# Squared sums on VectorE, channel sums as one matmul with a column of ones, and the gate of the SE layer at other steps

## The chip, the cores and the metric

The kernel runs on one core of a Trainium2 chip. The metric is the device time of one execution in microseconds; the time before is the median of three runs.

## The reference, cut to what matters

```
x = x + conv(gn(x))          # conv: three 768x768 channel products with layer norms and gelus between
x = x + se(gn(x))            # se: x * hardsigmoid(mean over pixels @ W.T + b)

h = gelu(layernorm(h @ W1.T + b1) * g1 + beta1)      # 16 images of 768 channels x 1024 pixels
h = gelu(layernorm(h @ W2.T + b2) * g2 + beta2)      # layernorm over the 768 channels of a pixel
h = h @ W3.T + b3
```

## The kernel before

Each image has its channels on the partitions (6 blocks of 128) and its pixels in two tiles of 512. Images go in eight pairs; a pair is six jobs: layers 1 and 2 of both images ("fast" jobs, roles 0 to 3, 7 steps of a seven-product scheme) and layer 3 of both ("plain" jobs, roles 4 and 5, 8 steps). A step is 27 matmuls of 128x512, three for each product, since every operand is split into a high part (ScalarE) and a low part (VectorE). For each fast job, ScalarE squares the four blocks, GpSimd adds the squares over the six channel blocks, and TensorE sums over the partitions: per tile four matmuls, each with 128 pixels as the loaded weights and one column of ones moving, so that the sums come out with pixels on the partitions. VectorE turns them into variances and GpSimd into reciprocal roots; these go to DRAM, come back broadcast, and VectorE multiplies them in while the next job's matmuls run. Every engine takes its instructions in program order; all loads and the small transfers are on one queue, issued in order by SyncE, while ScalarE issues the stores of finished images.

Of the kernel before, what the change touches and what calls it, by code (L numbers as in the profile page):

```python
# [8 lines left out]
ALU = mybir.AluOpType  # L9
# [113 lines left out]
def small_at(n):  # L123

    q, r, found = n // 6, role(n), []
    if n > 0 and fast(n - 1):
        found += [(2, 1, ("ln0", n - 1)), (3, 1, ("ln1", n - 1))]
    if r == 5:
        if q + 1 < PAIRS:
            found += [(2, 1, ("gx1", 2 * q + 2)), (3, 1, ("gx2", 2 * q + 2))]  # L130
        found += [(2, 1, ("yg1", 2 * q)), (3, 1, ("yg2", 2 * q))]
    if r == 0:
        if q > 0:
            found += [(1, 2, ("gx1", 2 * q + 1)), (2, 1, ("gx2", 2 * q + 1))]
            found += [(2, 2, ("yg1", 2 * q - 1)), (3, 1, ("yg2", 2 * q - 1))]
        else:
            found += [(6, 1, ("gx1", 1)), (6, 2, ("gx2", 1))]
    return found
# [11 lines left out]
W3_JOB = 2  # L150
STAGES = 4
# [4 lines left out]
XS_LOAD = {(4, 8): (0,), (5, 1): (1,), (5, 3): (2,), (5, 4): (3,), (5, 6): (4,), (5, 7): (5,)}  # L156


def program(nc, x, W1, b1, g1, beta1, W2, b2, g2, beta2, W3, b3, LW, Lb, out):
# [9 lines left out]
    with ctx:  # L169
# [68 lines left out]

        def half_at(no):
            return (small if no % 2 else turn)[:, 0:HC]  # L240
# [22 lines left out]
        lw_loaded = [sem(f"lw_loaded{r}") for r in range(T)]  # L263
        r_stored = [sem(f"r_stored{i}") for i in range(TILES)]
# [5 lines left out]
        pool_step = sem("pool_step")  # L270
# [27 lines left out]
        sum_made = sem("sum_made")  # L298
# [64 lines left out]
        def _(sp):  # L363
# [61 lines left out]
            def spread_rstd(n, tile):  # L425
                count = fasts(n)
                sp.wait_ge(rstd_ready, 2 * count + tile + 1)
                sp.dma_start(r_dram[tile].rearrange("(p b) -> p b", p=P), lnr[:, tile, :]).then_inc(r_stored[tile], 16)
                sp.wait_ge(r_stored[tile], 16 * (count + 1))
# [39 lines left out]
            for n in range(JOBS):  # L469
                q, r = n // 6, role(n)  # L470
                nxt = q + 1 < PAIRS
                for k in range(1, steps(n) + 1):
                    if n == 0 and k in (5, 6):
                        store_w1(k)
                    if n == 1 and k in (3, 4):
                        spread_rstd(0, k - 3)
# [5 lines left out]
                    if n == W3_JOB:  # L482
                        pieces = store_pieces(pieces, N_W2 + 2 * (k - 1))
# [12 lines left out]
                    if n > 1 and fast(n - 1) and k in (3, 4):  # L496
                        spread_rstd(n - 1, k - 3)
# [6 lines left out]
                    if (r, k) == (0, 2) and q > 0:  # L504
                        load_x(2 * q + 1)
# [3 lines left out]
                    if r == 5:  # L509
# [7 lines left out]
                        if k == 6:  # L517
                            load_lw(2 * q, 4, 6)
# [20 lines left out]
        def _(pe):  # L539
# [8 lines left out]
            def ln_sum(n, tile):  # L548
                claim("small", ln_read, 2 * fasts(n) + tile + 1)
                pe.wait_ge(sum_made, 2 * fasts(n) + tile + 1)  # L550
                for b in range(BLK):
                    mm = nc.tensor.matmul(small[:, b:b + 1], sqsum[:, tile, b:TOK:BLK], ones[:, 0:1], start=True,  # L552
                                          stop=True)
                mm.then_inc(ln_made, 1)
# [21 lines left out]
            def turn_half(no, raw, loaded, tc, half):  # L576

                pe.wait_ge(raw_loaded, 16 * loaded)
                claim("small" if no % 2 else "turn", half_used, no + 1)
# [5 lines left out]
            def turns(n, k, c):  # L585
# [3 lines left out]
                elif n == W3_JOB and c == 2 and k <= 6:  # L589
                    for no in (2 * k - 2, 2 * k - 1):  # L590
                        turn_half(12 + no, W3_RAW, 3, no // 2, no % 2)
# [82 lines left out]
        def _(act):  # L674
# [107 lines left out]
            def weights(n, k):  # L782
# [8 lines left out]
                elif n == W3_JOB and k <= 6:  # L791
                    high_piece(N_W2 + 2 * k - 2)
                    high_piece(N_W2 + 2 * k - 1)

            def job_fast(n):
                q, r = n // 6, role(n)
                late = n > 0 and fast(n - 1)
                for k in range(1, FAST + 1):
# [11 lines left out]
                    if k == 2:  # L810
                        copy_out(n, 0)
                        high(n, 3)
                        if r == 1 and q > 0:
                            excite(2 * q - 1, 1)
                    if k == 3:
                        high(n, 4)
                        square(n, 0)
                    if k == 4:
# [22 lines left out]
                    if k == 7:  # L841
# [11 lines left out]
                        elif r == 0:  # L853
                            excite(2 * q - 1, 0)
                    weights(n, k)

            def job_plain(n):
                q, r = n // 6, role(n)
                nxt = q + 1 < PAIRS
                for k in range(1, PLAIN + 1):  # L860
# [10 lines left out]
                    if r == 5 and nxt:  # L871
# [3 lines left out]
                        if k == 5:  # L875
                            prep(2 * q + 2, 2)
                    if k == 6 and (r == 4 or nxt):
# [3 lines left out]
                    if r == 5 and nxt and k == 6:  # L881
                        prep(2 * q + 2, 3)
# [4 lines left out]
                    if r == 5 and k >= 7:  # L887
                        excite(2 * q, k - 7)
# [24 lines left out]
        def _(pool):  # L913
# [14 lines left out]
            def add(n, no):  # L928

                tile = (0, 1, 0, 1)[no]  # L930
                total, first = sqsum[:, tile, :], no < 2
                pool.wait_ge(sq_ready, 4 * fasts(n) + no + 1)
                if first:
                    wait(pool, ln_made, 2 * fasts(n) + tile - 1)
                terms = [(sq[:, 0, :], sq[:, 1, :]), (total, sq[:, 2, :])] if first else \
                    [(total, sq[:, o, :]) for o in range(HALF)]
                for s, (a, b) in enumerate(terms):
                    wait(pool, pool_step, 10 * fasts(n) + (0, 2, 4, 7)[no] + s)
                    nc.gpsimd.tensor_tensor(total, a, b, ALU.add).then_inc(pool_step, 1)  # L939
                pool.wait_ge(pool_step, 10 * fasts(n) + (2, 4, 7, 10)[no])  # L940
                pool.nop(nofuse=True).then_inc(sq_used, 1)
                if not first:
                    pool.nop(nofuse=True).then_inc(sum_made, 1)

            def ln_rstd(n, tile):
                pool.wait_ge(ln_read, 2 * fasts(n) + tile + 1)
# [12 lines left out]
            for n in range(JOBS):  # L959
                q, r = n // 6, role(n)  # L960
                if n > 0 and fast(n - 1):
                    add(n - 1, 3)
                    ln_rstd(n - 1, 0)
                    ln_rstd(n - 1, 1)
                if r == 5:
                    if q + 1 < PAIRS:
                        x_rstd(2 * q + 2)
                    y_rstd(2 * q)
# [3 lines left out]
                if fast(n):  # L972
                    add(n, 0)
                    if n == 0:
                        x_rstd(1)
                    add(n, 1)
                    add(n, 2)
# [3 lines left out]
        def _(dve):  # L981
# [39 lines left out]

            def ln_var(n, tile):
                dve.wait_ge(ln_made, 2 * fasts(n) + tile + 1)
                wait(dve, rstd_ready, 2 * fasts(n) + tile - 1)
                nc.vector.tensor_scalar(lnv[:, tile, :], small[:, 0:BLK], 1.0 / C, EPS_LN,  # L1025
                                        ALU.mult, ALU.add).then_inc(ln_read, 1)
# [181 lines left out]
            def weights(n, k):  # L1208
# [8 lines left out]
                elif n == W3_JOB and k <= 6:  # L1217
                    low_piece(N_W2 + 2 * k - 2)
                    low_piece(N_W2 + 2 * k - 1)

            def job_first():
# [26 lines left out]
                gn_shift(1)  # L1248
                add(n, 2)
                low(1, 0)  # L1250
                low(1, 1)
                t_sum(1, 1)

            def job_fast(n):
# [3 lines left out]
                for k in range(1, FAST + 1):  # L1258
                    if k == 1:
                        if r == 0:  # L1260
                            x1(n - 1, 3)
                        t_sum(n, 2)
                        if r == 0:
# [3 lines left out]
                        low(n, 2)  # L1267
                    if k == 2:
                        t_sum(n, 3)
                        if late:  # L1270
                            ln_var(n - 1, 0)
                        if r == 0:
                            gn_var(0, 2 * q + 1)
                            gn_spread(1, prev)
                        low(n, 3)
                    if k == 3:
# [6 lines left out]
                        low(n, 4)  # L1283
                        if late:
                            ln_var(n - 1, 1)
                        t_sum(n, 4)
                    if k == 4:
# [3 lines left out]
                        if late:  # L1291
                            normalise(n - 1, 1)
                    if k == 5:
                        low(n, 6)
                        if late:
                            normalise(n - 1, 2)
                        if r == 0:
                            squeeze(prev, 0, 3)
                    if k == 6:
                        add(n, 1)  # L1300
                        if late:
                            normalise(n - 1, 3)
                        if r == 0:
                            squeeze(prev, 3, 4)
                        low(n + 1, 0)
                        if r == 0:
                            squeeze(prev, 4, 6)
                    if k == 7:
                        add(n, 2)
                        if r == 0:  # L1310
                            gate(prev)
                        low(n + 1, 1)
                        if fast(n + 1):
                            t_sum(n + 1, 1)
                    weights(n, k)

            def job_plain(n):
# [3 lines left out]
                for k in range(1, PLAIN + 1):  # L1321
                    if k == 1:
                        if r == 4:
                            low(n, 2)
                        else:
                            x1(n - 1, 3)
                            y_stats(n - 1, 3)
                            if nxt:
                                x_stats_here(im + 2, 3)
                                gn_mean_x(im + 2)  # L1330
                            gn_mean_y(im)
                    if k == 2:
                        if r == 4:
                            ln_var(n - 1, 0)
                        else:
                            low(n, 2)
                            if nxt:
                                gn_spread(0, im + 2)
                            gn_spread(1, im)
                    if k == 3:  # L1340
                        low(n, 3)
                        if r == 4:
                            ln_var(n - 1, 1)
                        else:
                            if nxt:
                                x_stats(q, 0)
                                x_stats(q, 1)
                                gn_var(0, im + 2)
                            gn_var(1, im)
                    if k in (4, 5):  # L1350
                        if r == 5 and k == 4:
                            if nxt:
                                gn_shift(im + 2)
                            squeeze_input(im)
# [4 lines left out]
                    if k == 4 and r == 5 and nxt:  # L1359
                        x_stats(q, 2)  # L1360
                    if k == 6:
                        if r == 4:
                            normalise(n - 1, 2)
                            normalise(n - 1, 3)
                        if r == 4 or nxt:
                            low(n + 1, 0)
                        if r == 5:
                            squeeze(im, 0, 4)
                            if nxt:
                                x_stats(q, 3)  # L1370
                    if k == 7:
                        if r == 5:
                            squeeze(im, 4, 6)
                            gate(im)
# [100 lines left out]
```

## Time and profile before

| | |
|---|---|
| time, median of 3 runs (lowest, highest) | 2510.18 us (2499.67, 2511.11) |
| the profiled execution's own time, and its span | 2511.47 us, 2509.7 us |
| TensorE matmul busy | 2360.9 us, 94% |
| VectorE busy | 1752.9 us, 70% |
| ScalarE busy | 1340.8 us, 53% |
| GpSimd busy | 738.2 us, 29% |
| chain that ended last: TensorE, DMA, VectorE, GpSimd | 44%, 20%, 12%, 8% |
| granted TensorE clock, mean; 2460 to 2480 us; 2480 to 2490; 2490 to 2500 | 0.972; 1.00; 0.67; 0.50 |

Busy times are shares of the span, and the engines run at the same time. The matmuls overlap in their records: one takes 394 ns by its record, but the next follows after 0.23 us. The granted clock is a fraction of full speed.

### The profile page before, as it was taken

The numbers are of one execution on the slowest core, as the hardware profiler recorded it, in microseconds if no ns is written. First come the engines' busy times: TensorE is split into PE (matmuls) and PEld (weight loads), VectorE is DVE, ScalarE is ACT, GpSimd is POOL, SyncE is SP. The second block draws the span as 40 slices with busy tenths as digits, with TensorE's granted clock in tenths as the row PEclk, the third lists the DMA queues.
The fourth block names the chain that finished last, engine by engine and source line by source line (L and its number), as shares of the span: only waits on it lengthen the run. The fifth ranks groups of instructions, "written<-read, shape, count | busy, mean of one in ns | idle before, by whom it ended". The sixth has DMA issues, their size and how long they took to land.

```text
span 2509.7 us, 27066 instructions
## 1 busy us (share of the span) xinstructions
PE 2360.9 (94%) x10260; PEld 1957.6 (78%) x10260; DVE 1752.9 (70%) x1952; ACT 1340.8 (53%) x1416; POOL 738.2 (29%) x427
## 2 busy tenths in 40 slices
PE   5889998999989999899999999899998999989995
PEld 4777886888878888688877888788886888868884
DVE  7777686766857667674867757776686766867655
ACT  4666435663467625575347643575535664357621
POOL 1333203441034400354004530154202532034410
PEclk9999999999989999999999999999999999999997
DMA  6678557675676737757386673766648675576723
GB/s 250 242 284 284 210 189 262 208 248 170 231 281 190 256 128 288 251 187 245 120 317 243 214 240 131 297 228 223 240 142 303 204 240 189 198 295 204 261 72 119
DMA packets 165872, 557.45 MB, mean 222 GB/s; under 512 B 23280, under 2 KB 31728, under 8 KB 132464
## 3 DMA queue, kind: packets, MB, share of 16 engines
q1 hardware_dynamic: 140592, 508.52, 57.9%
q10 hardware_dynamic: 25152, 47.21, 5.3%
q8 instruction: 82, 1.34, 0.2%
q14 instruction: 46, 0.38, 0.0%
HBM read 483.94 MB, written 71.74 MB: 221 GB/s over the span
## 4 chain that ended last, share of the span: by engine, by line
PE 44%; DMA 20%; DVE 12%; POOL 8%; ACT 7%; issue 5%; SPq 2%; ACTq 0%; POOLq 0%; DVEq 0%
PE products L640 14%; PE products L643 14%; PE products L642 14%; POOL sqsum L939 7%; DMA r_dram<-scal 5%; DMA m_dram<-scal 4%; DMA out<-grp 4%; DMA bc<-r_dram 3%; PE small L552 2%; DVE grp L1020 2%; DVE grp L1031 2%; ACT sq L700 2%; ACT grp L732 2%; DMA sq<-in_L_conv_W 2%; DVE a_lo L985 2%
## 5 line engine op out<-in xcount | busy, mean ns | idle before, releaser
L640 PE MATMUL products<-a_hi,wr 128*128 128x512 f32 x3168 | 1264.6, 399 | 80.9 <-DVE grp L1020 68.4
L643 PE MATMUL products<-a_lo,wr 128*128 128x512 f32 x3168 | 1248.1, 394 | 0.0
L642 PE MATMUL products<-a_hi,wr 128*128 128x512 f32 x3168 | 1247.2, 394 | 0.0
L985 DVE TENSOR_TENSOR a_lo<-grp,a_hi 128x1536 fp32r<-128x1536 f32 x288 | 541.9, 1882 | 350.8 <-ACT a_hi L710 349.0
L640 PEld LDWEIGHTS products<-a_hi,wr 128*128 128x128 f32 x3168 | 605.6, 191 | 215.3 <-issue 83.6
L710 ACT ACTIVATE a_hi<-grp 128x1536 fp32r<-128x1536 f32 x288 | 427.6, 1487 | 593.0 <-PE products L643 458.9
L643 PEld LDWEIGHTS products<-a_lo,wr 128*128 128x128 f32 x3168 | 603.0, 190 | 129.7
L642 PEld LDWEIGHTS products<-a_hi,wr 128*128 128x128 f32 x3168 | 605.1, 191 | 122.4
L939 POOL TENSOR_TENSOR sqsum<-sqsum,sq 128x512 f32<-128x512 f32 x256 | 477.8, 1866 | 162.9 <-ACT sq L700 147.9
L717 ACT ACTIVATE grp<-grp,vec 128x512 f32<-128x512 f32 x384 | 284.1, 806 | 185.5 <-DVE grp L1031 185.5
L1031 DVE TENSOR_TENSOR grp<-grp,bc 128x1536 f32<-128x1536 f32 x128 | 226.1, 1776 | 139.3 <-DMA bc<-r_dram 139.2
L939 POOL TENSOR_TENSOR sqsum<-sq 128x512 f32<-128x512 f32 x64 | 132.3, 2067 | 641.2 <-ACT sq L700 641.2
L700 ACT ACTIVATE sq<-grp 128x1536 f32<-128x1536 f32 x128 | 190.3, 1487 | 217.2 <-DVE grp L1020 186.3
L1011 DVE TENSOR_TENSOR grp<-grp 128x1536 f32<-128x1536 f32 x128 | 262.8, 2053 | 8.9 <-ACT grp L717 6.4
L687 ACT ACTIVATE grp<-products,vec 128x512 f32<-128x512 f32 x384 | 233.9, 679 | 8.7 <-PE products L643 8.7
L952 POOL TENSOR_TENSOR scal<-scal 128x1 f32<-128x1 f32 x16 | 8.7, 547 | 696.6 <-DVE scal L1104 696.6
L1020 DVE TENSOR_TENSOR grp<-products,grp 128x1536 f32<-128x1536 f32 x96 | 168.0, 1751 | 23.0 <-PE products L643 22.3
L1045 DVE SCALAR_TENSOR_TENSOR grp<-products,vec,grp 128x512 f32<-128x512 f32 x192 | 131.9, 741 | 42.6 <-PE products L643 42.6
L948 POOL TENSOR_TENSOR scal<-scal 128x4 f32<-128x4 f32 x64 | 109.5, 1711 | 137.5 <-DVE scal L1025 127.6
L552 PEld LDWEIGHTS small<-ones,sqsum 128*128 128x128 f32 x512 | 124.3, 325 | 13.7 <-issue 11.8
L732 ACT ACTIVATE grp<-grp,scal 128x1024 f32<-128x1024 f32 x90 | 105.1, 1231 | 52.3 <-DVE scal L1139 42.9
L725 ACT ACTIVATE grp<-grp,scal 128x1536 f32<-128x1536 f32 x61 | 99.4, 1668 | 46.5 <-DVE scal L1108 46.5
(99 smaller groups left out, 762.1 us busy)
## 6 DMA issues: line engine op xcount, KB each, us to landing
wr<-w_dram SPq DMA_DIRECT2D x249, 1152.0 KB, 6.9
grp<-in_x SPq DMA_DIRECT2D x64, 768.0 KB, 9.0
grp<-in_x SPq DMA_DIRECT2D x32, 1536.0 KB, 11.5
out<-grp ACTq DMA_DIRECT2D x60, 768.0 KB, 6.6
xs<-in_x SPq DMA_DIRECT2D x42, 512.0 KB, 6.2
bc<-r_dram SPq DMA_DIRECT2D x64, 256.0 KB, 5.0
xs<-in_L_conv_W SPq DMA_DIRECT2D x35, 384.0 KB, 9.7
sq<-in_L_conv_W SPq DMA_DIRECT2D x32, 384.0 KB, 4.2
```

Of the source, the lines that this page charges most:

```text
L640: nc.tensor.matmul(acc, hi, a_hi[:, a, c, :], start=(fresh and c == 0), stop=False, skip_group_check=True)
L642: nc.tensor.matmul(acc, lo, a_hi[:, a, c, :], start=False, stop=False, skip_group_check=True)
L643: mm = nc.tensor.matmul(acc, hi, a_lo[:, a, c, :], start=False, stop=(c == HALF - 1), skip_group_check=True)
L687: nc.scalar.activation(dst[:, o, :], products[:, HALF * banks(n, k) + o, :], ACT.Identity, bias=bias[layer][:, c:c + 1], scale=1.0).then_i ...
L700: nc.scalar.activation(sq[:], block(target(n), i), ACT.Square).then_inc(sq_ready, 1)
L710: nc.scalar.activation(a_hi[:, m % OPS], operand(n, j), ACT.Copy).then_inc(hi_ready, 1)
L717: g = nc.scalar.activation(t[:, o, :], t[:, o, :], ACT.Gelu, bias=bet[layer][:, c:c + 1], scale=gam[layer][:, c:c + 1])
L939: nc.gpsimd.tensor_tensor(total, a, b, ALU.add).then_inc(pool_step, 1)
L985: nc.vector.tensor_tensor(a_lo[:, m % OPS], operand(n, j), a_hi[:, m % OPS].bitcast(F32), ALU.subtract) \
L1011: nc.vector.tensor_tensor(*args, ALU.subtract).then_inc(t_made, 1)
L1020: nc.vector.tensor_tensor(t, products[:, HALF * g:HALF * (g + 1), :], t, ALU.add).then_inc(add_ready, 1)
L1031: nc.vector.tensor_tensor(t, t, bc[:, tile, :].unsqueeze(1).to_broadcast([P, HALF, TOK]), ALU.mult) \
```

## The change

The adds of squares move from GpSimd to VectorE. The sum over partitions becomes one matmul per tile, with a column of ones as the weights and 512 pixels moving; its result lies on one partition. VectorE forms the variances there, and a new transfer (`turn_var`) spreads them to 128 partitions before GpSimd takes the root. The small transfers are issued ahead of the step's weight load. The SE layer's work (group norm of y, squeeze, gate, excite), the next images' statistics and normalise calls go to other steps, and the second image of the next pair is loaded at the end of role 5 in place of role 0. The turned halves of W3 are spread over other steps.

```diff
@@ small_at
     if n > 0 and fast(n - 1):
-        found += [(2, 1, ("ln0", n - 1)), (3, 1, ("ln1", n - 1))]
+        found += [(2, 0, ("ln0", n - 1)), (3, 0, ("ln1", n - 1))]
     if r == 5:
+        found += [(2, 0, ("yg1", 2 * q)), (2, 2, ("yg2", 2 * q))]
...
+W3_MAKE = {0: 0, 1: 1, 2: 2, 3: 4, 4: 6, 5: 8, 6: 10, 7: 12}
...
@@ SyncE
+            def turn_var(n, tile):
+
+                sp.wait_ge(ln_read, 2 * fasts(n) + tile + 1)
+                sp.dma_start(lnv[:, tile, :], bc[0:1, tile, :]).then_inc(v_turned[tile], 16)
...
-                    if n == 1 and k in (3, 4):
-                        spread_rstd(0, k - 3)
+                    if n > 0 and fast(n - 1):
+                        if k == 2:
+                            turn_var(n - 1, 0)
+                        if k == 3:
+                            store_rstd(n - 1, 0)
+                            turn_var(n - 1, 1)
+                            spread_rstd(n - 1, 0)
+                        if k == 4:
+                            store_rstd(n - 1, 1)
+                            spread_rstd(n - 1, 1)
...
-                    if n > 1 and fast(n - 1) and k in (3, 4):
-                        spread_rstd(n - 1, k - 3)
...
-                    if (r, k) == (0, 2) and q > 0:
-                        load_x(2 * q + 1)
+                    if (r, k) == (5, 8) and nxt:
+                        load_x(2 * q + 3)
...
@@ TensorE
             def ln_sum(n, tile):
                 claim("small", ln_read, 2 * fasts(n) + tile + 1)
-                pe.wait_ge(sum_made, 2 * fasts(n) + tile + 1)
-                for b in range(BLK):
-                    mm = nc.tensor.matmul(small[:, b:b + 1], sqsum[:, tile, b:TOK:BLK], ones[:, 0:1], start=True,
-                                          stop=True)
-                mm.then_inc(ln_made, 1)
+                pe.wait_ge(sq_used, 4 * fasts(n) + tile + 3)
+                nc.tensor.matmul(small[0:1, :], ones[:, 0:1], sqsum[:, tile, :], start=True, stop=True).then_inc(ln_made, 1)
...
@@ ScalarE: job_fast
-                        if r == 1 and q > 0:
+                        if r == 2 and q > 0:
                             excite(2 * q - 1, 1)
                     if k == 3:
...
+                        if r == 1 and q > 0:
+                            excite(2 * q - 1, 0)
...
-                        elif r == 0:
-                            excite(2 * q - 1, 0)
@@ ScalarE: job_plain
-                    if r == 5 and k >= 7:
-                        excite(2 * q, k - 7)
+                    if r == 5 and k == 7:
+                        excite(2 * q, 1)
...
@@ GpSimd: add(n, no) is taken out; VectorE gets
+            def square_sum(n, no):
+
+                tile = (0, 1, 0, 1)[no]
+                total, first = sqsum[:, tile, :], no < 2
+                dve.wait_ge(sq_ready, 4 * fasts(n) + no + 1)
+                if first:
+                    wait(dve, ln_made, 2 * fasts(n) + tile - 1)
+                terms = [(sq[:, 0, :], sq[:, 1, :]), (total, sq[:, 2, :])] if first else \
+                    [(total, sq[:, o, :]) for o in range(HALF)]
+                for s, (a, b) in enumerate(terms):
+                    wait(dve, sq_step, 10 * fasts(n) + (0, 2, 4, 7)[no] + s)
+                    op = nc.vector.tensor_tensor(total, a, b, ALU.add)
...
             def ln_var(n, tile):
...
-                nc.vector.tensor_scalar(lnv[:, tile, :], small[:, 0:BLK], 1.0 / C, EPS_LN,
-                                        ALU.mult, ALU.add).then_inc(ln_read, 1)
+                nc.vector.tensor_scalar(bc[0:1, tile, :], small[0:1, :], 1.0 / C, EPS_LN, ALU.mult, ALU.add) \
+                    .then_inc(ln_read, 1)
...
@@ VectorE: job_fast
                     if k == 1:
...
                         t_sum(n, 2)
+                        if late:
+                            square_sum(n - 1, 2)
...
+                        if r == 1 and q > 0:
+                            squeeze(prev, 5, 6)
                     if k == 2:
...
                             ln_var(n - 1, 0)
+                            square_sum(n - 1, 3)
...
+                        if r == 1 and q > 0:
+                            gate(prev)
...
                     if k == 4:
                         if late:
                             normalise(n - 1, 0)
                         low(n, 5)
-                        if late:
-                            normalise(n - 1, 1)
+                        square_sum(n, 0)
                     if k == 5:
                         low(n, 6)
                         if late:
+                            normalise(n - 1, 1)
                             normalise(n - 1, 2)
...
-                            squeeze(prev, 4, 6)
                     if k == 7:
+                        square_sum(n, 1)
                         add(n, 2)
-                        if r == 0:
-                            gate(prev)
...
+                        if r == 0:
+                            squeeze(prev, 4, 5)
@@ VectorE: job_plain, role 5
                     if k in (4, 5):
...
+                        else:
+                            squeeze(im, 2 * (k - 4), 2 * (k - 3))
                     if k == 6:
...
+                        else:
+                            squeeze(im, 4, 6)
+                            gate(im)
...
-                            squeeze(im, 0, 4)
...
                     if k == 7:
-                        if r == 5:
-                            squeeze(im, 4, 6)
-                            gate(im)
```

## Rows read from the trace of the kernel before

**Rows 1.** Chain of waits, whole span: start us, us, what.

```profile
1439.37 8.97 DMA r_dram<-scal
1448.36 5.21 DMA bc<-r_dram
...
2392.72 1.64 PE small L552 x8
...
2486.09 2.94 PE products L669 x4
```

**Rows 2.** Costliest groups of the page, GpSimd and VectorE: busy us, mean ns.

```profile
L939 POOL TENSOR_TENSOR sqsum<-sqsum,sq 128x512 f32<-128x512 f32 x256 | 477.8, 1866 | 162.9 <-ACT sq L700 147.9
...
L1031 DVE TENSOR_TENSOR grp<-grp,bc 128x1536 f32<-128x1536 f32 x128 | 226.1, 1776 | 139.3 <-DMA bc<-r_dram 139.2
...
L1011 DVE TENSOR_TENSOR grp<-grp 128x1536 f32<-128x1536 f32 x128 | 262.8, 2053 | 8.9 <-ACT grp L717 6.4
```

**Rows 3.** Waits of TensorE: what it waited for, us in total, times, longest.

```profile
PE products L640 <- DVE grp L1020: 68.4, 18, 9.4
```

More of the change, by code:

```diff
@@ L126, in small_at @@
     if n > 0 and fast(n - 1):
-        found += [(2, 1, ("ln0", n - 1)), (3, 1, ("ln1", n - 1))]
+        found += [(2, 0, ("ln0", n - 1)), (3, 0, ("ln1", n - 1))]
     if r == 5:
+        found += [(2, 0, ("yg1", 2 * q)), (2, 2, ("yg2", 2 * q))]
         if q + 1 < PAIRS:
-            found += [(2, 1, ("gx1", 2 * q + 2)), (3, 1, ("gx2", 2 * q + 2))]
-        found += [(2, 1, ("yg1", 2 * q)), (3, 1, ("yg2", 2 * q))]
+            found += [(2, 1, ("gx1", 2 * q + 2)), (3, 0, ("gx2", 2 * q + 2))]
     if r == 0:
@@ L153 @@
 N_W3 = 4 * 3
-XS_LOAD = {(4, 8): (0,), (5, 1): (1,), (5, 3): (2,), (5, 4): (3,), (5, 6): (4,), (5, 7): (5,)}
+XS_LOAD = {(4, 8): (0,), (5, 1): (1,), (5, 4): (2,), (5, 5): (3,), (5, 7): (4, 5)}
 def program(nc, x, W1, b1, g1, beta1, W2, b2, g2, beta2, W3, b3, LW, Lb, out):
@@ L237, in stage, with half_bank @@
             return place_.rearrange("p (h o) -> p h o", h=2)
+        def half_bank(no):
+            if no < 12:
+                return "small" if no % 2 else "turn"
+            return "turn" if no % 2 or no == 12 else "small"
         def half_at(no):
-            return (small if no % 2 else turn)[:, 0:HC]
+            return {"small": small, "turn": turn}[half_bank(no)][:, 0:HC]
         def xs_plane(t):
@@ L263, in program @@
         lw_loaded = [sem(f"lw_loaded{r}") for r in range(T)]
+        v_turned = [sem(f"v_turned{i}") for i in range(TILES)]
         r_stored = [sem(f"r_stored{i}") for i in range(TILES)]
@@ L269, in program @@
         end_stored = sem("end_stored")
-        pool_step = sem("pool_step")
+        sq_step = sem("sq_step")
         stored = [sem(f"stored{h}") for h in range(2)]
@@ L297, in program @@
         sq_used = sem("sq_used")
-        sum_made = sem("sum_made")
         b_made = sem("b_made")
@@ L423, in store_pieces, with store_rstd @@
                 return max(first, end)
-            def spread_rstd(n, tile):
+            def turn_var(n, tile):
+                sp.wait_ge(ln_read, 2 * fasts(n) + tile + 1)
+                sp.dma_start(lnv[:, tile, :], bc[0:1, tile, :]).then_inc(v_turned[tile], 16)
+            def store_rstd(n, tile):
                 count = fasts(n)
@@ L428, in spread_rstd @@
                 sp.dma_start(r_dram[tile].rearrange("(p b) -> p b", p=P), lnr[:, tile, :]).then_inc(r_stored[tile], 16)
+            def spread_rstd(n, tile):
+                count = fasts(n)
                 sp.wait_ge(r_stored[tile], 16 * (count + 1))
@@ L482, in _ @@
                     if n == W3_JOB:
-                        pieces = store_pieces(pieces, N_W2 + 2 * (k - 1))
+                        pieces = store_pieces(pieces, N_W2 + W3_MAKE[k - 1])
                     if n == W3_JOB + 1 and k == 1:
@@ L516, in _ @@
                             spread_means(2 * q)
-                        if k == 6:
+                        if k == 5:
                             load_lw(2 * q, 4, 6)
@@ L578, in turn_half @@
                 pe.wait_ge(raw_loaded, 16 * loaded)
-                claim("small" if no % 2 else "turn", half_used, no + 1)
+                claim(half_bank(no), half_used, no + 1)
                 for o in range(HALF):
@@ L588, in turns @@
                         turn_half(no, W2_RAW, 2, no // 4 + HALF * (no // 2 % 2), no % 2)
-                elif n == W3_JOB and c == 2 and k <= 6:
-                    for no in (2 * k - 2, 2 * k - 1):
+                elif n == W3_JOB and c == (1 if k == 1 else 2):
+                    for no in range(W3_MAKE[k - 1], W3_MAKE[k]):
                         turn_half(12 + no, W3_RAW, 3, no // 2, no % 2)
@@ L790, in weights @@
                         high_piece(no)
-                elif n == W3_JOB and k <= 6:
-                    high_piece(N_W2 + 2 * k - 2)
-                    high_piece(N_W2 + 2 * k - 1)
+                elif n == W3_JOB:
+                    for no in range(W3_MAKE[k - 1], W3_MAKE[k]):
+                        high_piece(N_W2 + no)
             def job_fast(n):
@@ L876, in job_plain @@
                             prep(2 * q + 2, 2)
+                            prep(2 * q + 2, 3)
                     if k == 6 and (r == 4 or nxt):
@@ L880, in job_plain @@
                         gelu(n - 1, 2)
-                    if r == 5 and nxt and k == 6:
-                        prep(2 * q + 2, 3)
+                    if r == 5 and k == 6:
+                        excite(2 * q, 0)
                     if k == 7 and (r == 4 or nxt):
@@ L926, in _ @@
                                     pattern=[[PPG, P // PPG], [0, PPG]], channel_multiplier=-1).then_inc(const_ready, 2)
[L928 to L943, printed above, removed]
             def ln_rstd(n, tile):
-                pool.wait_ge(ln_read, 2 * fasts(n) + tile + 1)
+                pool.wait_ge(v_turned[tile], 16 * (fasts(n) + 1))
                 wait(pool, r_stored[tile], 16 * fasts(n))
@@ L961, in _ @@
                 if n > 0 and fast(n - 1):
-                    add(n - 1, 3)
                     ln_rstd(n - 1, 0)
@@ L965, in _ @@
                 if r == 5:
+                    y_rstd(2 * q)
                     if q + 1 < PAIRS:
                         x_rstd(2 * q + 2)
-                    y_rstd(2 * q)
                 if r == 0 and q > 0:
@@ L971, in _ @@
                     y_rstd(2 * q - 1)
[L972 to L977, printed above, removed]
+                if n == 0:
+                    x_rstd(1)
             y_rstd(B - 1)
@@ L1020, in add @@
                 nc.vector.tensor_tensor(t, products[:, HALF * g:HALF * (g + 1), :], t, ALU.add).then_inc(add_ready, 1)
+            def square_sum(n, no):
[9 more added lines that the diff above has]
+                    op = nc.vector.tensor_tensor(total, a, b, ALU.add)
+                    if s < len(terms) - 1:
+                        op.then_inc(sq_step, 1)
+                    else:
+                        op.then_inc(sq_used, 1)
+                dve.wait_ge(sq_used, 4 * fasts(n) + no + 1)
+                dve.nop(nofuse=True).then_inc(sq_step, 1)
             def ln_var(n, tile):
@@ L1216, in weights @@
                         low_piece(no)
-                elif n == W3_JOB and k <= 6:
-                    low_piece(N_W2 + 2 * k - 2)
-                    low_piece(N_W2 + 2 * k - 1)
+                elif n == W3_JOB:
+                    for no in range(W3_MAKE[k - 1], W3_MAKE[k]):
+                        low_piece(N_W2 + no)
             def job_first():
@@ L1282, in job_fast @@
                             squeeze_input(prev)
-                        low(n, 4)
                         if late:
                             ln_var(n - 1, 1)
+                        low(n, 4)
                         t_sum(n, 4)
@@ L1290, in job_fast @@
                         low(n, 5)
-                        if late:
-                            normalise(n - 1, 1)
+                        square_sum(n, 0)
                     if k == 5:
@@ L1302, in job_fast @@
                             normalise(n - 1, 3)
+                        low(n + 1, 0)
                         if r == 0:
                             squeeze(prev, 3, 4)
-                        low(n + 1, 0)
-                        if r == 0:
-                            squeeze(prev, 4, 6)
                     if k == 7:
+                        square_sum(n, 1)
                         add(n, 2)
-                        if r == 0:
-                            gate(prev)
                         low(n + 1, 1)
@@ L1323, in job_plain @@
                         if r == 4:
+                            square_sum(n - 1, 2)
                             low(n, 2)
@@ L1327, in job_plain @@
                             y_stats(n - 1, 3)
+                            gn_mean_y(im)
                             if nxt:
@@ L1330, in job_plain @@
                                 gn_mean_x(im + 2)
-                            gn_mean_y(im)
                     if k == 2:
@@ L1334, in job_plain @@
                             ln_var(n - 1, 0)
+                            square_sum(n - 1, 3)
                         else:
+                            gn_spread(1, im)
                             low(n, 2)
@@ L1338, in job_plain @@
                                 gn_spread(0, im + 2)
-                            gn_spread(1, im)
                     if k == 3:
-                        low(n, 3)
                         if r == 4:
@@ L1344, in job_plain @@
                         else:
+                            gn_var(1, im)
                             if nxt:
+                                gn_var(0, im + 2)
                                 x_stats(q, 0)
[L1347 to L1351, printed above, removed]
+                            squeeze_input(im)
                             if nxt:
                                 gn_shift(im + 2)
-                            squeeze_input(im)
+                        low(n, 3)
+                        if r == 5 and nxt:
+                            x_stats(q, 1)
+                    if k in (4, 5):
                         x1(n, k - 4)
@@ L1358, in job_plain @@
                             normalise(n - 1, k - 4)
-                    if k == 4 and r == 5 and nxt:
-                        x_stats(q, 2)
+                        else:
+                            squeeze(im, 2 * (k - 4), 2 * (k - 3))
                     if k == 6:
@@ L1364, in job_plain @@
                             normalise(n - 1, 3)
+                        else:
+                            squeeze(im, 4, 6)
+                            gate(im)
                         if r == 4 or nxt:
                             low(n + 1, 0)
-                        if r == 5:
-                            squeeze(im, 0, 4)
-                            if nxt:
-                                x_stats(q, 3)
+                        if r == 5 and nxt:
+                            x_stats(q, 2)
                     if k == 7:
-                        if r == 5:
-                            squeeze(im, 4, 6)
-                            gate(im)
-                            if nxt:
-                                x_stats(q, 4)
                         if r == 4 or nxt:
@@ L1380, in job_plain @@
                             t_sum(n + 1, 1)
+                            x_stats(q, 3)
+                            x_stats(q, 4)
                         elif nxt:
```

## The prediction

> TensorE bounds the kernel: 94% busy, with matmuls 0.23 us apart through nearly every step. What shortens its own stream counts in full; work on other engines counts only where it makes TensorE wait.
>
> The channel sums are in that stream. One tile's eight small instructions hold TensorE for 1.64 us [rows 1]. The new form, one matmul of 512 fp32 columns, has a relative at the end of the kernel: 768 such columns took 2.94 us [rows 1], at a clock that had dropped to half after a pause. So 512 columns are about 1.96 us at half clock, and by estimate 1.0 us at full clock. With 64 tiles the gain is 64 x 0.64 = 41 us.
>
> Second, TensorE waited 68.4 us in 18 waits for VectorE's adds of products [rows 3]. These lie mostly where the last image's SE work stands in VectorE's order and waits for its means. The change spreads that work and takes a 3 MB load out of the queue ahead of the means. I expect about 45 us of it back.
>
> Against it, VectorE gets 320 adds of 512 columns. A third of 1776 ns [rows 2] is 0.59 us, with overhead 0.65, so 208 us. Part returns: without GpSimd's 610 us of adds the subtractions, 2053 ns on average [rows 2], should come down to about 1.75 us. VectorE would stand near 77% busy, still under TensorE, but its order gets tighter and I allow 16 us of new waits. The extra transfer of variances need not lengthen the chain, since the small transfers now go ahead of the step's weight load.
>
> Sum: 2510 - 41 - 45 + 16 = 2440 us.
>
> The strongest way to a slower kernel: the extra transfer queues behind weight loads as the store of the roots does (8.97 us [rows 1]), normalise holds up VectorE, and if 5 us of that reach TensorE in each of 32 fast jobs, with the waits on SE unchanged, the time is 2510 - 41 + 160 = 2629 us.
>
> I predict 2440 us, with a range of 2395 to 2490 us; chances: faster by over 0.5% 0.84, within 0.5% 0.06, slower by over 0.5% 0.10.

## The result, and the profile after

The kernel became faster, by much less than forecast.

| | before | after |
|---|---|---|
| time, median of 6 runs (lowest, highest) | 2509.92 us (2499.67, 2512.74) | 2487.7 us (2484.77, 2492.29) |
| ratio of the times, 95% interval | | 0.9918 (0.9897 to 0.9938) |
| span of the profiled execution | 2509.7 us | 2490.5 us |
| TensorE matmul busy; idle (span less busy) | 2360.9 us; 148.8 us | 2318.8 us; 171.7 us |
| VectorE busy | 1752.9 us | 1893.8 us |
| GpSimd busy | 738.2 us | 95.8 us |

TensorE's busy time fell by 42 us, but its idle time rose by 23 us. The lines after that answer to the rows of before follow. First the chain of waits of the kernel after (start us, us, what), which answers to [rows 1]:

```profile
1173.55 0.95 PE small L571 x2
...
1427.09 11.80 DMA r_dram<-scal
1438.91 5.34 DMA bc<-r_dram
1444.28 1.77 DVE grp L1046
```

A tile's channel sums hold TensorE for 0.95 us instead of 1.64 us. The store of the reciprocal roots, 2 KB, took 11.80 us on this chain; in [rows 1] it took 8.97 us.

The costliest groups of the page of the kernel after (busy us, mean ns, then idle before and its releaser) answer to [rows 2]:

```profile
L1046 DVE TENSOR_TENSOR grp<-grp,bc 128x1536 f32<-128x1536 f32 x128 | 220.9, 1752 | 147.0 <-DMA bc<-r_dram 147.0
...
L1007 DVE TENSOR_TENSOR grp<-grp 128x1536 f32<-128x1536 f32 x128 | 224.1, 1751 | 7.6 <-ACT grp L734 5.9
L1029 DVE TENSOR_TENSOR sqsum<-sqsum,sq 128x512 f32<-128x512 f32 x256 | 176.3, 689 | 6.6
```

An add of squares takes VectorE 0.69 us; GpSimd took 1.87 us. The subtractions (L1007) came down from 2053 to 1751 ns. VectorE's normalise (L1046) still waits for the broadcast roots, 147.0 us now and 139.2 us before.

The waits of TensorE in the kernel after (what it waited for, us in total, times, longest) answer to [rows 3]:

```profile
PE products L657 <- DVE grp L1016: 47.2, 28, 4.6
PE products L657 <- ACT grp L704: 20.0, 9, 3.1
PE small L571 <- DVE sqsum L1029: 19.5, 17, 3.0
```

The waits for VectorE's adds of products fell from 68.4 us to 47.2 us, but are 28 instead of 18: the long ones became shorter and new ones came. The waits for ScalarE's copies (20.0 us) and for the sums of squares (19.5 us) are mostly new: before they were 4.1 us, and 5.4 us with GpSimd making the sums.

Where they lie is seen when the 27 matmuls of each step are counted off in the trace. The table gives the mean time of a job (from its first matmul of products to that of the next job) over the second to the seventh pair, in us, worked out from the starts of the matmuls. The two columns on the right belong to the experiments.

| role | before | after | residual's load later | extra transfer away |
|---|---|---|---|---|
| 0 (layer 1, SE of the last image) | 55.0 | 50.4 | 50.1 | 50.5 |
| 1 (layer 1) | 49.1 | 46.1 | 45.9 | 46.5 |
| 2 (layer 2) | 48.0 | 46.6 | 46.6 | 46.8 |
| 3 (layer 2) | 47.7 | **53.3** | 46.0 | 48.8 |
| 4 (layer 3) | 52.6 | 51.4 | 51.3 | 52.6 |
| 5 (layer 3, SE) | 50.0 | 50.9 | 50.7 | 50.7 |
| a pair | 302.3 | 298.6 | 290.6 | 295.8 |

Role 3 alone became slower, by 5.6 us, in its steps 5, 6 and 7 (6.2, 7.2, 6.2 us before; 8.5, 9.3, 7.6 us after). The timeline of such a job in the kernel after, with the rows of SyncE (SPq, the issue of transfers), VectorE, ScalarE and TensorE picked out (start us, us, engine, line, operation; in brackets the idle time before and what ended it):

```profile
1424.03 0.48 SPq L434 DMA_DIRECT2D scal<-bc  x1
1424.55 0.59 SPq L414 DMA_DIRECT2D wr<-w_dram  x1
1425.19 1.57 SPq L385 DMA_DIRECT2D grp<-in_x  x2
1427.09 1.93 SPq L439 DMA_DIRECT2D r_dram<-scal  x1
1430.24 0.49 SPq L434 DMA_DIRECT2D scal<-bc  x1
1438.91 0.33 SPq L447 DMA_DIRECT2D bc<-r_dram  x1
...
1444.28 1.76 DVE L1046 TENSOR_TENSOR grp<-grp,bc 128x1536 f32<-128x1536 f32 x1 [10.72 <-DMA bc<-r_dram]
...
1446.07 2.23 ACT L734 ACTIVATE grp<-grp,vec 128x512 f32<-128x512 f32 x3 [8.11 <-DVE grp L1046]
1448.20 1.81 ACT L704 ACTIVATE grp<-products,vec 128x512 f32<-128x512 f32 x3
...
1449.01 0.48 PE L657 MATMUL products<-a_hi,wr 128*128 128x512 f32 x1 [2.13 <-ACT grp L704]
```

Read it from the top. At 1425.19 us SyncE issues the two halves of the residual (`grp<-in_x`, 1536 KB each), right behind a weight load of 1152 KB. The store of the roots (`r_dram`), issued at 1427.09, and the second tile's variances (`scal<-bc`), issued at 1430.24, go onto the same queue behind 4.2 MB. SyncE can issue the broadcast of the roots only when the store has landed, at 1438.91 us, 11.8 us after its issue. VectorE sat idle for 10.72 us before the normalise. ScalarE's gelu follows it, and ScalarE's next copy of products (L704), which stands behind the gelu in program order, ends a wait of TensorE.

The first tile's variances (`scal<-bc` at 1424.03 us) go out ahead of the weight load and the residual, not behind them, and SyncE issues in program order: the loads went out only when those variances were there. The same job in the kernel before, SyncE's rows:

```profile
1431.45 1.61 SPq L379 DMA_DIRECT2D grp<-in_x  x2
1439.00 0.33 SPq L408 DMA_DIRECT2D wr<-w_dram  x1
1439.37 0.44 SPq L428 DMA_DIRECT2D r_dram<-scal  x1
1448.36 0.32 SPq L433 DMA_DIRECT2D bc<-r_dram  x1
```

There the residual went out 7.9 us ahead of the store of the roots; in the kernel after it goes out 1.9 us ahead of it. Counted from the job's first matmul, its first half is issued at 6.7 us before and at 12.4 us after (means of role 3 over the second to the seventh pair); its last half lands at 20.7 and 26.5 us, and the store at 24.0 and 26.7 us.

Over the second to the seventh pair, the store of the first tile's roots lands on average 12.3 us after its issue in role 3 of the kernel after (3.8, 3.7 and 9.5 us in roles 1, 2 and 4), and the second tile's variances take 9.4 us there (2.0, 4.7 and 5.7 us). VectorE did not sit idle before the second tile's normalises in these role 3 jobs, so it is the first tile's chain that counts. Role 4 has a long wait of the store too and loses nothing: its first broadcast lands 24.4 us after its first matmul, no later than in role 2 (25.5 us), which loses nothing either.

### The profile page after: what moved, and what is told of

It reads as the page before. It is cut to its first block, busy times and chain, and to the rows that moved or that the text cites. A ratio compares the mean times of both kernels' runs of the same rounds, so it can differ in the third digit from the quotient of the medians.

```text
span 2490.5 us, 26298 instructions
## 1 busy us (share of the span) xinstructions
PE 2318.8 (93%) x9876; PEld 1835.8 (74%) x9876; DVE 1893.8 (76%) x2272; ACT 1338.7 (54%) x1416; POOL 95.8 (4%) x107
## 4 chain that ended last, share of the span: by engine, by line
issue 46%; PE 30%; DVE 11%; DMA 9%; POOL 2%; ACT 2%; SPq 0%; POOLq 0%; ACTq 0%; DVEq 0%
PE products L657 10%; PE products L659 9%; PE products L660 9%; DMA r_dram<-scal 4%; DMA xs<-in_x 3%; POOL scal L949 2%; DVE grp L1046 2%; DVE a_lo L981 2%; DMA bc<-r_dram 2%; DVE grp L1007 1%; DVE grp L1060 1%; DVE ystat L1069 1%; DVE grp L1016 1%; PE small L571 1%; ACT a_hi L727 1%
## 5 line engine op out<-in xcount | busy, mean ns | idle before, releaser
L657 PE MATMUL products<-a_hi,wr 128*128 128x512 f32 x3168 | 1264.7, 399 | 82.1 <-DVE grp L1016 47.2
L981 DVE TENSOR_TENSOR a_lo<-grp,a_hi 128x1536 fp32r<-128x1536 f32 x288 | 504.6, 1752 | 204.4 <-ACT a_hi L727 197.2
L1046 DVE TENSOR_TENSOR grp<-grp,bc 128x1536 f32<-128x1536 f32 x128 | 220.9, 1752 | 147.0 <-DMA bc<-r_dram 147.0
L704 ACT ACTIVATE grp<-products,vec 128x512 f32<-128x512 f32 x384 | 233.7, 679 | 0.5 <-PE products L660 0.5
L1007 DVE TENSOR_TENSOR grp<-grp 128x1536 f32<-128x1536 f32 x128 | 224.1, 1751 | 7.6 <-ACT grp L734 5.9
L1029 DVE TENSOR_TENSOR sqsum<-sqsum,sq 128x512 f32<-128x512 f32 x256 | 176.3, 689 | 6.6
L1016 DVE TENSOR_TENSOR grp<-products,grp 128x1536 f32<-128x1536 f32 x96 | 168.3, 1753 | 8.4 <-DVE sqsum L1029 6.8
L949 POOL TENSOR_TENSOR scal<-scal 128x4 f32<-128x4 f32 x64 | 76.1, 1188 | 1535.5 <-DMA scal<-bc 1535.5
L1069 DVE BATCH_NORM_STATS2 ystat<-grp 128x6 f32<-128x512 f32 x192 | 119.7, 679 | 0.0
L571 PE MATMUL small<-sqsum,ones 128*1 128x512 f32 x128 | 65.3, 591 | 19.5 <-DVE sqsum L1029 19.5
L1077 DVE BATCH_NORM_STATS2 xstat<-xs 128x6 f32<-128x512 f32 x84 | 53.8, 682 | 31.5 <-DMA xs<-in_x 31.5
```

Of the source, the lines that this page charges most:

```text
L657: nc.tensor.matmul(acc, hi, a_hi[:, a, c, :], start=(fresh and c == 0), stop=False, skip_group_check=True)
L704: nc.scalar.activation(dst[:, o, :], products[:, HALF * banks(n, k) + o, :], ACT.Identity, bias=bias[layer][:, c:c + 1], scale=1.0).then_i ...
L981: nc.vector.tensor_tensor(a_lo[:, m % OPS], operand(n, j), a_hi[:, m % OPS].bitcast(F32), ALU.subtract) \
L1007: nc.vector.tensor_tensor(*args, ALU.subtract).then_inc(t_made, 1)
L1016: nc.vector.tensor_tensor(t, products[:, HALF * g:HALF * (g + 1), :], t, ALU.add).then_inc(add_ready, 1)
L1029: op = nc.vector.tensor_tensor(total, a, b, ALU.add)
```

## Experiments

Theory Q, as it stood before the runs: the extra transfer puts a second small transfer into the chain of the layer norm, and in role 3 both stand behind the load of the residual; the queue's delay passes through VectorE and ScalarE to TensorE. Theory V: VectorE, with 320 more adds, issues its work too late, whatever the queue does. The five kernels were timed on a chip where the kernel before took 2502.2 us (the last one beside 2504.2 us); by its ratio the kernel after would take 0.9918 x 2502.2 = 2482 us there.

### The residual's load at step 5 of role 3

```diff
-                    if (r, k) == (3, 2):
+                    if (r, k) == (3, 5):
                         load_residual(2 * q)
```

> The changed kernel, with the 3 MB load of the residual moved from step 2 to step 5 of role 3, so that the small transfers of that job no longer stand behind it. Theory Q (queue): in role 3 the store of the roots lands 12.3 us after its issue and the second turned variance 9.3 us after, both behind the residual; VectorE waits for the broadcast, and TensorE loses the time. Then role 3 falls from 53.3 us to 46 to 47.5 us, and the kernel takes 2430 to 2450 us. Theory V (VectorE): the adds of squares and the new order fill VectorE, and its instructions come too late whatever the queue does. Then role 3 stays above 51 us and the kernel takes 2475 to 2490 us.

Measured: 2429.62 us (2429.21 to 2431.25), ratio to before 0.9711 (0.9685 to 0.9736): about 52 us less than the changed kernel. Role 3 took 46.0 us. The timeline of the same job as above, for this kernel, with the rows of SyncE and VectorE's first normalise:

```profile
1390.28 0.48 SPq L434 DMA_DIRECT2D scal<-bc  x1
1390.80 0.59 SPq L414 DMA_DIRECT2D wr<-w_dram  x1
1393.33 0.32 SPq L439 DMA_DIRECT2D r_dram<-scal  x1
1396.49 0.48 SPq L434 DMA_DIRECT2D scal<-bc  x1
1397.06 0.54 SPq L447 DMA_DIRECT2D bc<-r_dram  x1
...
1407.46 1.65 SPq L385 DMA_DIRECT2D grp<-in_x  x2
...
1402.17 1.76 DVE L1046 TENSOR_TENSOR grp<-grp,bc 128x1536 f32<-128x1536 f32 x1 [2.37 <-DMA bc<-r_dram]
```

The store landed 2.9 us after its issue in place of 11.8 us, the broadcast was issued 3.7 us after it in place of 11.8 us, and VectorE waits 2.37 us in place of 10.72 us. The waits of TensorE in this kernel:

```profile
PE products L657 <- DVE grp L1016: 27.8, 15, 4.5
...
PE small L571 <- DVE sqsum L1029: 17.4, 16, 3.0
...
PE products L657 <- ACT grp L704: 1.6, 1, 1.6
```

The waits for adds of products fell from 47.2 to 27.8 us and those for ScalarE's copies from 20.0 to 1.6 us. VectorE does the same work as in the changed kernel (1894.1 and 1893.8 us busy), so theory V falls: with a clear queue it does not hold TensorE up in role 3.

### The same move in the kernel before

The same two lines, in the kernel before.

> The kernel before, with the same load moved from step 2 to step 5 of role 3 and nothing else. It tells whether the residual's place cost that kernel as much. Theory Q, with the extra transfer as its second half: role 3 took 47.7 us there, of which 3.6 us are channel sums and 42.9 us are steps, so only about 1.3 us a job can come back: 2495 to 2510 us, the same within 0.6%. If the load's place were worth 40 us to either kernel whatever the chain's length, it would take 2460 to 2475 us. Theory V expects no change, 2505 to 2515 us.

Measured: 2493.69 us (2491.86 to 2497.33), ratio 0.9967 (0.9954 to 0.9979), so 8.5 us less, 1.3 us below the lower end of the first forecast; role 3 went from 47.7 to 46.4 us. The load stood at the same step before, and cost that kernel a sixth of what it costs the changed one.

### The adds of squares back on GpSimd

```diff
+            def add(n, no):
 ...
                 if n > 0 and fast(n - 1):
+                    add(n - 1, 3)
                     ln_rstd(n - 1, 0)
 ...
-                if n == 0:
-                    x_rstd(1)
+                if fast(n):
+                    add(n, 0)
+                    if n == 0:
+                        x_rstd(1)
+                    add(n, 1)
+                    add(n, 2)
 ...
-            def square_sum(n, no):
```

`add` stands on GpSimd, as in the kernel before; VectorE's `square_sum` goes with its eight calls.

> The changed kernel, with the adds of squares back on GpSimd in the order of the kernel before; the one-matmul sums, the extra transfer and the new places of the SE work stay. Theory Q: role 3 stays at 51 us or more since the queue is as it was, and the kernel takes 2475 to 2510 us. Theory V: role 3 falls to 48 us or less, the waits of the channel sums for VectorE go (19.5 us), and the kernel takes 2420 to 2450 us.

Measured: 2508.68 us (2503.96 to 2511.82), ratio 1.0025 (1.0013 to 1.0038): some 27 us more than the changed kernel, against theory V's 2420 to 2450 us. Role 3 stayed at 52.8 us. So the adds on VectorE are not the cost; with the channel sums at their new, earlier place they are a gain. TensorE's waits in this kernel show why:

```profile
PE products L657 <- DVE grp L1036: 52.6, 23, 4.3
PE small L571 <- POOLq L959: 43.0, 37, 2.0
```

The channel sums waited 43.0 us for GpSimd's adds, where they waited 19.5 us for VectorE's. In the kernel before, with the sums one product later, they waited only 5.4 us for GpSimd's, so the gain belongs to the adds and the new place together.

### The extra transfer taken away

```diff
-                nc.tensor.matmul(small[0:1, :], ones[:, 0:1], sqsum[:, tile, :], start=True, stop=True).then_inc(ln_made, 1)
+                for b in range(BLK):
+                    mm = nc.tensor.matmul(small[:, b:b + 1], sqsum[:, tile, b:TOK:BLK], ones[:, 0:1], start=True,
+                                          stop=True)
+                mm.then_inc(ln_made, 1)
 ...
-                        if k == 2:
-                            turn_var(n - 1, 0)
 ...
-                            turn_var(n - 1, 1)
 ...
-                pool.wait_ge(v_turned[tile], 16 * (fasts(n) + 1))
+                pool.wait_ge(ln_read, 2 * fasts(n) + tile + 1)
```

and the variance of before on 128 partitions.

> The changed kernel, with the channel sums as four matmuls a tile again (pixels on partitions), so that the extra transfer of variances falls away; the adds on VectorE and the new places stay. The four matmuls cost TensorE 42 us more by the busy times of the two traces. Theory Q: the second tile's chain in role 3 loses its 9.3 us transfer, but the store of the first tile still stands behind the residual; role 3 gets back 3 to 5 us a job net of the longer sums' 1.3 us, and the kernel takes 2490 to 2510 us. Theory V: nothing is got back but a shorter variance operation, and the kernel takes 2515 to 2530 us.

Measured: 2464.06 us (2461.05 to 2466.95), ratio 0.9843 (0.9811 to 0.9875). It has the longer sums again, and is still some 18 us faster than the changed kernel. That is outside both forecasts: the transfer cost more than the estimate of theory Q. VectorE's variance operation also became shorter (155 in place of 672 ns, 64 times, on an engine with slack). Role 3 took 48.8 us. The residual goes out at 6.7 us after the job's first matmul again, as in the kernel before, and the store lands at 21.2 us and the first broadcast at 25.9 us; steps 4 to 7 take 6.1 us each. So what the extra transfer did to the first tile's chain was above all to hold the residual's load back. VectorE's wait for the broadcast, in this kernel:

```profile
DVE grp L1046 <- DMA bc<-r_dram: 35.3, 9, 6.2
```

It was 147.0 us in 32 waits in the changed kernel, and 74.8 us in 32 with the load moved.

### Both: no extra transfer, and the load at step 5

The edits of the first and the fourth experiment together.

> The changed kernel with both edits: channel sums as four matmuls a tile without the extra transfer, and the residual's load at step 5 of role 3. With only the load moved the kernel took 2429.6 us, with only the extra transfer taken away 2464.1 us. If the cost is the extra transfer standing behind the residual's load (theory Q), moving the load is worth little once that transfer is gone: role 3 goes from 48.8 us to 46.5 to 47 us, 14 to 18 us in all, and the kernel takes 2445 to 2455 us; the one-matmul sums, on a clear queue, are then worth 15 to 25 us. If the load's place costs the same whatever stands behind it, the kernel takes 2405 to 2420 us, and the one-matmul sums gain nothing even on a clear queue.

Measured: 2466.28 us (2462.02 to 2469.44), ratio 0.9844 (0.9822 to 0.9866). Without the extra transfer the load's place is worth nothing that can be measured (0.9843 and 0.9844, each with an interval of about 0.003 to either side). The rival, a fixed cost of the load's place, falls. The time lies 11 us above the upper end of theory Q's forecast: role 3 stayed at 48.5 us because its first two steps, 8.6 and 9.2 us, hold the longer channel sums and their waits, while its last four take 6.1 us each with the load at either place.

| ratio to before | load at step 2 | load at step 5 |
|---|---|---|
| four matmuls, no extra transfer | 0.9843 | 0.9844 |
| one matmul, extra transfer (the change) | 0.9918 | 0.9711 |

## Why the prediction was wrong in its size

A pair of images is six jobs, roles 0 to 5; role 3 is layer 2 of the pair's second image. The residual is the input image, 3 MB, that is loaded again to be added to layer 3's output.

The direction was right, and 2487.7 us lies inside the range, but the gain is 22 us where 70 us were forecast. The main cause is the transfer that spreads the variances over the partitions. SyncE issues in program order, and in each role 3 job this transfer's wait for the variances stands ahead of the load of the residual: on average the load goes out 12.4 us after the job's first matmul in place of 6.7 us, and the store of the roots, now right behind it, lands 12.3 us after its own issue. Without the extra transfer the load goes out at 6.7 us again. VectorE waits for the roots, ScalarE for VectorE, and TensorE for ScalarE and VectorE. With that load moved three steps later and nothing else, the changed kernel took 2429.6 us, about 52 us less, while the same move gave the kernel before 8.5 us and gave nothing once the extra transfer was taken away (2464.1 us without the move, 2466.3 us with it).

- **Cheaper channel sums, 41 us: right.** A tile's sums went from 1.64 to 0.95 us, 44 us for 64 tiles; TensorE's busy time fell by 42.1 us. What they are worth in time depends on the queue: with the load moved, one matmul and its transfer took 2429.6 us and four matmuls without a transfer 2466.3 us, a gain of some 35 us (the kernel before took 2502.2 us beside the first and 2504.2 us beside the second). With the load in its place the same comparison is a loss of some 18 us.
- **SE work spread over the steps, 45 us: right, as far as the jobs' times tell.** Role 0 went from 55.0 to 50.4 us and role 1 from 49.1 to 46.1 us. Less the 1.4 us that the sums give role 1, that is 6.2 us a pair, 43 us for the seven pairs that have such work in role 0; most of it lies in one step of role 0, the sixth, which went from 14.9 to 10.0 us. No run changed this part alone.
- **VectorE's adds, 208 us of work under TensorE: right.** They took 220 us (256 at 0.69 us and 64 at 0.68 us), and VectorE's busy time rose by only 141 us, for its other work became quicker with GpSimd silent. With the adds back on GpSimd the kernel took 2508.7 us, so they are no loss. What they did cost TensorE lies near the 16 us that were allowed for new waits: the channel sums waited 19.5 us for them, and 5.4 us for GpSimd's adds before.
- **The failed step: "The extra transfer of variances need not lengthen the chain, since the small transfers now go ahead of the step's weight load", which put the transfer's cost at nothing.** The first tile's variances do go ahead, and land in 2.0 us. But being ahead, their wait holds back what SyncE issues behind them, in role 3 a weight load of 1152 KB and the residual of 3072 KB, and the store of the roots, a step later, goes behind all of it. It lands 12.3 us after its issue. Role 3 became 5.6 us longer although its sums became 1.4 us shorter: 7 us in each of eight pairs, 56 us of new waits, where 16 us were allowed. Of the 7 us, 5.8 lie in steps 5 to 7, which take 6.1 us each when the load is moved; the rest is mostly the sums' waits for VectorE's adds. So the sum comes to 2510 - 44 - 43 + 56 = 2479 us; role 5, 1.0 us longer in each of seven pairs for a cause that stays open, brings it to 2486 us.
- **The way to a slower kernel, small transfers held up behind loads until normalise is late, named the end of this chain** and priced it at 5 us in each of 32 jobs. It happened in the eight role 3 jobs alone, and at 7 us. Roles 1, 2 and 4 did not become longer.

On the queue, the Trainium skill's page "DMA: Bandwidth & Descriptors", section "Queues, rings and completion order", says that on each DMA engine descriptors are consumed in the order of the ring. The trace agrees: behind 4.2 MB of loads a 2 KB store landed after 11.8 us, and with the residual out of its way in 2.9 us.

Why the delay reached TensorE in role 3: there the first tile's broadcast landed 31.6 us after the job's first matmul. In role 2, which lost nothing, it landed at 25.5 us, in role 3 with the load moved at 23.2 us and without the extra transfer at 25.9 us. Before the change it came at 29.1 us in role 3, with a loss of about 1.3 us a job. The chain already stood at the end of its slack in this job; the extra transfer took it past. The limit is not one number for all jobs: in role 1 of the kernel before a first broadcast at 30.1 us cost no time in steps 4 to 7.

## What to carry to other kernels

In these traces a small transfer costs what has been issued ahead of it on its queue, not its bytes: the 2 KB store took 2.9 us with the residual out of its way and 11.8 us behind it. And a transfer that is put ahead of a load makes the load wait for the transfer's own data, since SyncE issues in order. Before adding a hop to a chain of small transfers, list for each job what SyncE issues between the first hop and the last, and when each load will then go out; look at the job with the largest load, since an average over jobs hides it. How late a chain may be is read from the job's own times, not from whether VectorE waits for it: here VectorE waited 32 times for the broadcast, once for each fast job, but TensorE lost time behind it in role 3 alone.

## What the runs showed that was not expected

TensorE's clock fell after short waits. In a role 3 job of the changed kernel TensorE waited 2.74 us and, 9 us later, 2.93 us; after the second wait nine matmuls took 3 us. In the role 3 job of the timeline above, the clock was 0.55 over the 3.8 us after a wait of 2.13 us. Three rows of the table by stretch of the kernel after (us, stretch length, then busy time and count of TensorE matmuls, weight loads, VectorE, ScalarE, GpSimd, then granted clock, DMA share, GB/s):

```profile
1155.00:1160.00 5.00, 2.07 (x9) 1.49 (x8) 5.00 (x4) 3.82 (x5) 0.00 (x0) 0.92 1.00 424
1160.00:1163.00 3.00, 3.00 (x9) 2.33 (x9) 3.00 (x3) 3.00 (x4) 0.00 (x0) 0.56 1.03 436
1163.00:1166.00 3.00, 3.00 (x15) 2.46 (x14) 2.75 (x3) 1.65 (x2) 0.00 (x0) 1.00 0.18 77
```

The granted clock was 0.56 in the middle stretch, mostly the lower level of 1.2 GHz, and the matmuls came 0.43 us apart in place of 0.23 us. So these waits cost more than their own length. With the residual's load moved, TensorE's idle time fell by 42.9 us (171.7 to 128.8 us) and its busy time by another 19.5 us (2318.8 to 2299.3 us) for the same matmuls; how much of the second is the clock and how much the modelled ends of matmuls before a wait was not separated.

With GpSimd's adds gone, VectorE's subtractions of 1536 elements fell from 2053 to 1751 ns on average and the low parts from 1882 to 1752 ns; with the adds of squares put back on GpSimd they were 2000 and 1892 ns again. The Trainium skill's page "GPSIMD Engine Reference", section "1. Specifications", says that GpSimd's interfaces to SBUF are shared with VectorE, with contention for VectorE instructions that have two SBUF inputs. The trace agrees: both groups read two operands from SBUF, while the add that reads one operand from PSUM took 1751 ns before and 1753 ns after.
